# Attention's row totals: two partial sums folded into one on GpSimd, and four products in place of eight on TensorE

## The chip, the cores and the metric

The kernel runs on one core of a Trainium2 chip. A core has five engines with queues of their own: TensorE (PE; its weight loads are listed apart as PEld), VectorE (DVE), ScalarE (ACT), GpSimd (POOL) and SyncE (SP, which here only issues DMAs). They are tied together by semaphores: an instruction can raise one when it is done, and an engine can wait until one has reached a number. The metric is the time of one execution on the device in microseconds (us); lower is better.

## The reference

Two layers, each with a group normalisation in front and a residual around it. The change lies in the first, an attention over a 64x64 image with 2 batches and 4 heads of 64 channels:

```python
q = q.reshape(B * NUM_HEADS, DIM_HEAD_QK, HW).transpose(0, 2, 1)      # HW = 4096
attn = jnp.einsum('bnd,bdm->bnm', q, k) * SCALE + pos_embed_rel(q, height_rel, width_rel)
attn = jax.nn.softmax(attn, axis=-1)
out = jnp.einsum('bnm,bmd->bnd', attn, v)
...
x = x + _L0_conv_ref(_gn(x), ...)      # the attention
x = x + _L1_conv_ref(_gn(x), ...)      # a state-space layer with a scan over 4096 places
```

The softmax needs, for each query, the total of its exponentials over all 4096 keys; the output is divided by it.

## The kernel before, in words

Each head's 4096 queries are cut into 8 blocks of 512. There are 2 x 4 x 8 = 64 blocks, done one after the other. A block goes through its 4096 keys in 16 steps (`g` in the code); a step takes two tiles of 128 keys. Keys lie on the 128 partitions and queries along the columns, so a step's scores are two pieces of 128x512, side by side as 128x1024.

In each step TensorE computes the scores (lines 708, 709, 712) into one of two PSUM buffers, ScalarE takes the exponential of 128x1024 into one of four buffers of `probs` (line 471), TensorE multiplies these with the values two steps later (`weigh`, line 722), and GpSimd adds them to a running sum `p_sum` of 128x1024 (line 371; step 0 and 1 are added to each other, line 367). The scores of a step wait for the exponential two steps before, since they use its buffer. In eight of the sixteen steps (2, 5, 8 and 11 to 15) VectorE adds the width term to the scores (`add_width`, line 553) in place of TensorE's product on line 712.

Beside this, the maximum over the keys is prepared for the next block: TensorE computes another 32 products (`max_scores`, line 693) in steps 0 to 10, VectorE reduces each (`column_max`, line 533), and from these makes the maxima of the queries in step 11 (`query_max`: two row sums on line 541, a reduction on line 543), which ScalarE subtracts (line 445) and TensorE turns (`turn`, line 700). GpSimd computes two small differences for the next block (`low_parts`, line 342), before its sums of step 6 and of step 9. In the last block of a head TensorE makes the projections for the next head (lines 667 and 673) in place of the early maxima.

The end of a block is worked into the next one. `p_sum` then holds, for every query, 128 partitions times two halves of partial sums; it has two buffers, `sl`, for blocks in turn. In step 4 of the next block TensorE makes the totals (`totals`, lines 726 to 735): for each of 4 tiles of 128 queries two products with a column of ones, one for each half, accumulated in PSUM. The tile of `p_sum` is the stationary operand, so the result is one column. VectorE inverts the totals (`invert_totals`, line 566), TensorE spreads them over 64 partitions in step 5 (`spread`, line 741), VectorE normalises in step 6 (lines 571 and 574), and SP stores the block. The last block of a batch has no next one, and its totals come right after its last products.

Order and waits are written out by hand. `totals` waits for `sum_pool`, a semaphore that GpSimd raises with every sum. ScalarE also waits for `sum_pool` before it overwrites a buffer of `probs`, four steps later. GpSimd's first sum of a block waits for the totals of two blocks before (`total_mm`, line 366). At the start of a head, GpSimd's queue also issues three DMAs with the second half of the head's keys (`keys_over`, line 334) ahead of its first sum.

Of the kernel before, what the change touches and what calls it, by code (L numbers as in the profile page):

```python
# [12 lines left out]
ALU = mybir.AluOpType  # L13
# [5 lines left out]
P = 128  # L19
# [10 lines left out]
GK = 2  # L30
NG = NKT // GK
# [17 lines left out]
def stand_apart(e, passed):  # L49


    e.sem_inc(passed, 1)
# [46 lines left out]
def attention_layer(nc, x, x1, v_rows, w_qk, w_v, height_rel, width_rel, key_hot, row_hot, identity, group_mean):  # L99
# [16 lines left out]
    with ExitStack() as ctx:  # L116
        def sb(name, shape, dt=F32):
            return ctx.enter_context(nc.sbuf_tensor(name, shape, dt))

        def sem(name):  # L120
            return ctx.enter_context(nc.semaphore(name))
# [15 lines left out]
        p_sum = sb("a_p_sum", [P, 2, GK, QB])  # L137
# [13 lines left out]
        ones = sb("a_ones", [P, D])  # L151
# [9 lines left out]
        mi = ctx.enter_context(nc.psum_tensor("a_mi", [P, 512], F32))  # L161
# [8 lines left out]
        v_out = [sem(f"a_v_out{k}") for k in range(RP)]  # L170
        v_mm, v_act, add_dve = (sem("a_" + n) for n in ("v_mm", "v_act", "add_dve"))
        res_in, x1_out = ([sem(f"a_{n}{k}") for k in range(2)] for n in ("res_in", "x1_out"))
        ones_set, hot_in = sem("a_ones_set"), sem("a_hot_in")
        passed = t["passed"] = sem("a_passed")
        proj_mm, prep_act, prep_dve = (sem("a_" + n) for n in ("proj_mm", "prep_act", "prep_dve"))
# [4 lines left out]
        score_mm, exp_act, sum_pool, pv_mm, half_dve, oa_read, total_mm, rec_dve, spread_mm, norm_dve, out_dve, less_act = (  # L180
            sem("a_" + n) for n in ("score_mm", "exp_act", "sum_pool", "pv_mm", "half_dve", "oa_read", "total_mm",
                                    "rec_dve", "spread_mm", "norm_dve", "out_dve", "less_act"))

        EXP0, PV0, SUM0 = 2, RP, RP

        def exp_count(B, g):

            return EXP0 + B * NG + g + 1
# [25 lines left out]
        def unit_bank(u):  # L214
            return sc[:, (u % 4) // 2, u % 2, :]
# [9 lines left out]
        def main_blocks(e, body, first, last):  # L225

            body(0, 0, 0 if first else 2, 2)
            body(0, 1, 2, 2)
            with e.Fori(1, NB // 2 - 1) as ii:
                body(ii, 0, 2, 2)  # L230
                body(ii, 1, 2, 2)
            body(NB // 2 - 1, 0, 2, 1)
            body(NB // 2 - 1, 1, 2, 0 if last else 3)

        def all_heads(e, head):

            head(0, True, False)
            with e.Fori(1, HEADS - 1) as h:
                head(h, False, False)
            head(HEADS - 1, False, True)  # L240
# [71 lines left out]
        @block.gpsimd  # L312
        def _(pool):
            pool.dma_start(k_row[D:P, :], row_hot).then_inc(hot_in, 16)
            for half in range(2):
                pool.dma_start(x_twice[half * D:half * D + D, :], key_hot[:, 0:P]).then_inc(hot_in, 16)
            pool.dma_start(k_pos[D:P, :], key_hot).then_inc(hot_in, 16)
            nc.gpsimd.memset(ones[:, :], 1.0).then_inc(ones_set, 1)
            nc.gpsimd.memset(r_less[:, :, 0:D], 0.0).then_inc(ones_set, 1)
            pool.sem_inc(sum_pool, SUM0)  # L320
            with pool.Fori(0, BATCH) as b:

                def head(h, first, last):
                    H = b * HEADS + h

                    def keys_over(H, part, scored):

                        pool.wait_ge(prep_act, H * PREP_ACT + 8 * part + 8)
                        pool.wait_ge(prep_dve, H * PREP_DVE + 4 * part + 4)
                        pool.wait_ge(score_mm, scored)  # L330
                        stand_apart(pool, passed)
                        keys = slice(part * L // 2, (part + 1) * L // 2)
                        for dst, src in ((k_hl[0:D], k_pos[0:D]), (k_row[0:D], k_pos[0:D]), (k_hl[D:P], k_low)):
                            pool.dma_start(dst[:, keys], src[:, keys]).then_inc(k_in[part], 16)

                    def low_parts(B, i, sl, n, sums):

                        pool.wait_ge(sum_pool, SUM0 + sums)
                        pool.wait_ge(first_act, 3 * B + 2 + n)
                        stand_apart(pool, passed)  # L340
                        dst, src, r = ((m_lo, q_all, slice(0, D)), (m_w, w_all, slice(D, P)))[n]
                        nc.gpsimd.tensor_tensor(dst[r, sl, :], src[r, bass.ds(i * QB, QB)], m_hi[r, sl, :], ALU.subtract).then_inc(low_pool, 1)
                        pool.wait_ge(low_pool, 2 * B + 1 + n)

                    if first:
                        for part in range(2):
                            keys_over(H, part, H * NB * NG)
                        low_parts(H * NB, 0, 0, 0, H * NB * NG)
                        low_parts(H * NB, 0, 0, 1, H * NB * NG)

                    def body(ii, sl, before, after):
                        i = 2 * ii + sl
                        B = H * NB + i
                        for g in range(1, NG):
                            if after in (1, 2) and g in (Q_LOW_AT, W_LOW_AT):
                                low_parts(B + 1, i + 1, 1 - sl, (Q_LOW_AT, W_LOW_AT).index(g), B * NG + g)
                            if after == 3 and g in LEAD_LOW:
                                low_parts(B + 1, 0, 0, LEAD_LOW.index(g), B * NG + g)
                            if after == 3 and g == LEAD_KEYS:
                                keys_over(H + 1, 0, B * NG + NG // 2)  # L360
                            if before and isinstance(i, int) and i == 0 and g == 1:
                                keys_over(H, 1, B * NG)
                            pool.wait_ge(exp_act, exp_count(B, g))
                            if g == 1:
                                if before:
                                    pool.wait_ge(total_mm, B - 1)
                                nc.gpsimd.tensor_tensor(p_sum[:, sl, :, :], probs[:, 0, :, :], probs[:, 1, :, :],  # L367
                                                        ALU.add).then_inc(sum_pool, 2)
                            else:
                                pool.wait_ge(sum_pool, SUM0 + B * NG + g)  # L370
                                nc.gpsimd.tensor_tensor(p_sum[:, sl, :, :], p_sum[:, sl, :, :], probs[:, g % RP, :, :],  # L371
                                                        ALU.add).then_inc(sum_pool, 1)

                    main_blocks(pool, body, first, last)

                all_heads(pool, head)

        @block.scalar
# [246 lines left out]
        def _(pe):  # L625
# [4 lines left out]
            with pe.Fori(0, BATCH) as b:  # L630
# [4 lines left out]
                for u in range(V_UNITS):  # L635
                    if u >= 4:
                        pe.wait_ge(v_act, b * V_UNITS + u - 3)
                    for tile in range(2):
                        keys = slice((2 * u + tile) * P, (2 * u + tile + 1) * P)
                        for k in range(KT):  # L640
                            mm = nc.tensor.matmul(unit_bank(u)[:, tile * C:(tile + 1) * C], xn[:, k, keys], w_val[:, k, :],
                                                  start=(k == 0), stop=(k == KT - 1))
# [4 lines left out]
                def head(h, first, last):  # L647
# [77 lines left out]

                    def totals(done, sl, heights):

                        pe.wait_ge(sum_pool, SUM0 + done * NG)
                        pe.wait_ge(rh_dve, heights)
                        pe.wait_ge(out_dve, done - 1)  # L730
                        for qt in range(QT):
                            for j in range(GK):
                                mm = nc.tensor.matmul(mi[:, qt:qt + 1], p_sum[:, sl, j, qt * P:(qt + 1) * P], ones[:, 0:1],
                                                      start=(j == 0), stop=(j == GK - 1))
                        mm.then_inc(total_mm, 1)

                    def spread(done):
# [17 lines left out]
                    def body(ii, sl, before, after):  # L755
# [16 lines left out]
                        for g in range(NG):  # L772
# [23 lines left out]
                            if before and g == TOTAL_AT:  # L796
                                totals(B, 1 - sl, B + 2 if near else B + 1)
# [16 lines left out]
                        if not after:  # L814
                            for g in (NG - 2, NG - 1):
                                weigh(B, g)
                            totals(B + 1, sl, B + 1)
                            spread(B + 1)
# [640 lines left out]
```

## Time and profile before

| what | value |
|---|---|
| median of 3 runs | 6314.74 us (6306.82 to 6329.73) |
| profiled execution, its own time | 6312.16 us |
| its span, first to last instruction | 6310.1 us |
| mean granted clock of TensorE | 0.957 of full |
| TensorE busy | 5748.7 us (91%) |
| VectorE busy | 4411.5 us (70%) |
| GpSimd busy | 3985.0 us (63%) |
| ScalarE busy | 2973.3 us (47%) |

Times in the profile are in microseconds from the first instruction. A span's clock is a share of 2.4 GHz: 1.00 is 2.4 GHz, 0.50 is 1.2 GHz. The attention fills the span from about 90 to 4045 us; the second layer follows. Where a row ends in a bracket, it gives how long the engine was idle ahead of it, and which instruction ended that.

### The profile page before, as it was taken

To read this page: it belongs to the slowest core of one execution; us is meant where nothing else is said; L and a number is where in the kernel's file an instruction comes from. 1 tells how busy PE (TensorE), PEld (TensorE's weight loads), DVE (VectorE), ACT (ScalarE), POOL (GpSimd) and SP (SyncE) were. 2 spreads that over 40 slices of the span, in tenths; PEclk is the share of its full clock that TensorE was granted. 3 is DMA by queue.
4 is the path that set the end of the run, shared out by engine and by line. 5 is a ranking of instruction groups with operands and counts; after the bars stand their busy time and mean duration, and the time that the engine had idled before them with its cause. 6 is when DMAs were issued, how large, how long until landed. Compare 5 with 4: busy or idle time off the path is not lost. (4 is left out here: it accounts for less than half of the span.)

```text
span 6310.1 us, 70489 instructions
## 1 busy us (share of the span) xinstructions
PE 5748.7 (91%) x19792; PEld 2778.5 (44%) x19792; DVE 4411.5 (70%) x5001; ACT 2973.3 (47%) x4432; POOL 3985.0 (63%) x1787
## 2 busy tenths in 40 slices
PE   6999999999997899999999999789999999999997
PEld 4455544554554555455454445433333333333332
DVE  3765675665664476566566566368888888988889
ACT  2444444444443344444444444256655656555563
POOL 0765665675666266566566566446777666776666
PEclk8999999999999799999999999889999999999999
DMA  3001000000000200100100100212222222222222
GB/s 100 4 5 25 13 5 17 21 5 17 21 5 32 56 6 5 32 6 3 34 4 5 31 7 5 79 47 72 76 78 75 74 67 79 84 75 73 72 72 72
DMA packets 148140, 246.12 MB, mean 39 GB/s; under 512 B 53776, under 2 KB 54544, under 8 KB 143392
## 3 DMA queue, kind: packets, MB, share of 16 engines
q1 hardware_dynamic: 143568, 214.41, 11.5%
q0 software_dynamic: 4240, 27.86, 2.1%
q8 instruction: 139, 2.28, 0.2%
q14 instruction: 193, 1.58, 0.1%
HBM read 191.35 MB, written 25.69 MB: 34 GB/s over the span
## 5 line engine op out<-in xcount | busy, mean ns | idle before, releaser
L371 POOL TENSOR_TENSOR a_p_sum<-a_p_sum,a_probs 128x1024 f32<-128x1024 f32 x896 | 2136.4, 2384 | 1108.7 <-ACT a_probs L471 1073.8
L471 ACT ACTIVATE a_probs<-a_scores 128x1024 f32<-128x1024 f32 x1024 | 1043.0, 1025 | 2008.7 <-DVE a_scores L553 1057.4
L533 DVE TENSOR_REDUCE a_col_max<-a_mx 128x8 f32<-128x512 f32 x2048 | 1349.3, 686 | 635.3 <-PE a_mx L693 629.6
L1082 POOL TENSOR_TENSOR m_work<-m_du,m_work 128x1024 f32<-128x1024 f32 x512 | 1212.2, 2378 | 565.8 <-DVE m_work L1231 453.0
L1256 DVE TENSOR_TENSOR_SCAN m_work<-m_da,m_state,m_work 128x512 f32<-128x512 f32 x1024 | 1255.6, 1267 | 101.9 <-ACT m_da L1182 90.9
L722 PE MATMUL a_oa<-a_probs,a_v 128*64 128x512 f32 x4096 | 1123.4, 627 | 9.7 <-DVE a_weighed L562 9.3
L1352 PE MATMUL m_yp<-m_work,m_ident 128*128 128x512 f32 x2048 | 1060.2, 642 | 0.0
L708 PE MATMUL a_scores<-a_m_lo,a_k_hl 128*128 128x512 f32 x2048 | 933.8, 456 | 108.3 <-ACT a_probs L471 106.3
L693 PE MATMUL a_mx<-a_k_pos,a_m_hi 128*128 128x512 f32 x2048 | 859.2, 448 | 90.2 <-DVE a_col_max L533 56.9
L709 PE MATMUL a_scores<-a_m_pos,a_k_row 128*128 128x512 f32 x2048 | 818.3, 400 | 0.0
L1182 ACT ACTIVATE m_da<-m_delta,m_a_neg 128x512 f32<-128x512 f32 x1024 | 680.8, 683 | 241.1 <-DVE m_work L1256 237.9
L708 PEld LDWEIGHTS a_scores<-a_m_lo,a_k_hl 128*128 128x128 f32 x2048 | 391.0, 191 | 791.9 <-ACT a_probs L471 491.5
L553 DVE TENSOR_TENSOR a_scores<-a_scores,a_w 128x1024 f32<-128x1024 f32 x448 | 544.1, 1226 | 266.9 <-PE a_scores L709 266.6
L1231 DVE TENSOR_TENSOR m_work<-m_work,m_cb 128x1024 f32<-128x1024 f32 x512 | 616.9, 1205 | 117.5 <-DVE m_work L1256 62.3
L693 PEld LDWEIGHTS a_mx<-a_k_pos,a_m_hi 128*128 128x128 f32 x2048 | 399.0, 195 | 410.9 <-DVE a_col_max L533 328.7
L1352 PEld LDWEIGHTS m_yp<-m_work,m_ident 128*128 128x128 f32 x2048 | 358.8, 195 | 387.0 <-issue 386.7
L712 PE MATMUL a_scores<-a_m_w,a_x_twice 128*128 128x512 f32 x1152 | 458.3, 398 | 0.0
L1345 PE MATMUL m_cb<-m_bc,m_pick 64*128 64x512 f32 x512 | 260.1, 508 | 185.7 <-DVE m_work L1231 170.3
L709 PEld LDWEIGHTS a_scores<-a_m_pos,a_k_row 128*128 128x128 f32 x2048 | 393.9, 192 | 53.5 <-issue 5.7
L1345 PEld LDWEIGHTS m_cb<-m_bc,m_pick 64*128 64x128 f32 x512 | 96.0, 187 | 600.4 <-DVE m_work L1231 340.6
L722 PEld LDWEIGHTS a_oa<-a_probs,a_v 128*64 128x64 f32 x4096 | 205.1, 136 | 315.3 <-issue 271.0
L367 POOL TENSOR_TENSOR a_p_sum<-a_probs 128x1024 f32<-128x1024 f32 x64 | 152.3, 2379 | 201.7 <-ACT a_probs L471 201.7
(142 smaller groups left out, 5068.2 us busy)
## 6 DMA issues: line engine op xcount, KB each, us to landing
m_work<-b_rows SPq DMA_DIRECT2D x512, 256.0 KB, 3.2
a_xn<-x SPq DMA_DIRECT2D x2, 4096.0 KB, 16.6
v_rows<-a_probs SPq DMA_DIRECT2D x128, 64.0 KB, 1.8
a_v<-v_rows SPq DMA_DIRECT2D x16, 512.0 KB, 4.8
a_k_hl<-a_k_pos POOLq DMA_DIRECT2D x16, 512.0 KB, 4.7
a_k_row<-a_k_pos POOLq DMA_DIRECT2D x16, 512.0 KB, 7.1
a_k_hl<-a_q POOLq DMA_DIRECT2D x16, 512.0 KB, 9.2
a_x_res<-x SPq DMA_DIRECT2D x64, 128.0 KB, 2.8
```

The costliest lines, as they stand in the source:

```text
L371: nc.gpsimd.tensor_tensor(p_sum[:, sl, :, :], p_sum[:, sl, :, :], probs[:, g % RP, :, :], ALU.add).then_inc(sum_pool, 1)
L471: nc.scalar.activation(probs[:, g % RP, :, :], sc[:, g % 2, :, :], ACT.Exp).then_inc(exp_act, 1)
L533: nc.vector.tensor_reduce(col_max[:, qt, c * 8:(c + 1) * 8], mx[:, k % 2, :].rearrange("p (y x) -> p y x", x=WW), AX.X, ALU.max).then_inc( ...
L693: nc.tensor.matmul(mx[:, k % 2, :], m_hi[:, sl, qt * P:(qt + 1) * P], k_pos[:, c * 512:(c + 1) * 512], start=True, stop=True).then_inc(mx_ ...
L708: nc.tensor.matmul(sc[:, g % 2, j, :], k_hl[:, keys], m_lo[:, sl, :], start=True, stop=False)
L709: mm = nc.tensor.matmul(sc[:, g % 2, j, :], k_row[:, keys], m_pos[:, sl, kt // (NKT // 2), :], start=False, stop=not width)
L722: mm = nc.tensor.matmul(oa[j * D:(j + 1) * D, :], v_all[:, g * GK + j, :], probs[:, g % RP, j, :], start=(g == 0), stop=(g == NG - 1))
L1082: nc.gpsimd.tensor_tensor(h[:, st % HR, :, :], du[:, q, 2 * pair:2 * pair + 2, :], b_all[:, st % BR, :].unsqueeze(1).to_broadcast([P, 2, T ...
L1182: nc.scalar.activation(da[:, da_bank(i, q), :], delta[:, q, 2 * pair + j, :], ACT.Exp, scale=a_neg[:, 2 * pair + j, n:n + 1]).then_inc(da_ ...
L1231: nc.vector.tensor_tensor(hc[:, slot % CR, :, :], h[:, slot % HR, :, :], cb[:, :].unsqueeze(1).to_broadcast([P, 2, T]), ALU.mult).then_inc ...
L1256: nc.vector.tensor_tensor_scan(h[:, st % HR, j, :], da[:, da_bank(i, q), :], h[:, st % HR, j, :], state[:, k, n:n + 1], ALU.mult, ALU.add) ...
L1352: mm = nc.tensor.matmul(yp[:, j, :], ident[:, :], hc[:, slot, j, :], start=(n == 0), stop=(n == NS - 1))
```

## The change

GpSimd adds, after its last sum of a block, the second half of `p_sum` onto the first half. It waits for its last sum, does this addition of 128x512, raises a new semaphore `fold_pool`, and waits until that is raised. `totals` waits for `fold_pool` in place of `sum_pool` and makes one product for each of the 4 tiles of queries, from the first half, in place of two.

```diff
+        fold_pool = sem("a_fold_pool")
...
                                 nc.gpsimd.tensor_tensor(p_sum[:, sl, :, :], p_sum[:, sl, :, :], probs[:, g % RP, :, :],
                                                         ALU.add).then_inc(sum_pool, 1)
+                        pool.wait_ge(sum_pool, SUM0 + B * NG + NG)
+                        nc.gpsimd.tensor_tensor(p_sum[:, sl, 0, :], p_sum[:, sl, 0, :], p_sum[:, sl, 1, :], ALU.add).then_inc(fold_pool, 1)
+                        pool.wait_ge(fold_pool, B + 1)
+                        stand_apart(pool, passed)
...
-                        pe.wait_ge(sum_pool, SUM0 + done * NG)
+                        pe.wait_ge(fold_pool, done)
                         pe.wait_ge(rh_dve, heights)
                         pe.wait_ge(out_dve, done - 1)
                         for qt in range(QT):
-                            for j in range(GK):
-                                mm = nc.tensor.matmul(mi[:, qt:qt + 1], p_sum[:, sl, j, qt * P:(qt + 1) * P], ones[:, 0:1],
-                                                      start=(j == 0), stop=(j == GK - 1))
+                            mm = nc.tensor.matmul(mi[:, qt:qt + 1], p_sum[:, sl, 0, qt * P:(qt + 1) * P], ones[:, 0:1], start=True, stop=True)
                         mm.then_inc(total_mm, 1)
```

`stand_apart` raises a semaphore that nothing waits for.

## Rows read from the trace of the kernel before

**Rows 1.** The page: busy time, share of the span and instructions of each engine.

```profile
PE 5748.7 (91%) x19792; PEld 2778.5 (44%) x19792; DVE 4411.5 (70%) x5001; ACT 2973.3 (47%) x4432; POOL 3985.0 (63%) x1787
```

**Rows 2.** Attention: from:to, length, busy PE PEld DVE ACT POOL (count), clock, DMA, GB/s.

```profile
1500.00:2000.00 500.00, 470.25 (x1998) 251.07 (x1996) 310.13 (x411) 212.85 (x284) 327.10 (x150) 0.98 0.06 14
```

**Rows 3.** Waits over the attention: us in total, times, longest us.

```profile
PE a_scores L708 <- ACT a_probs L471: 106.3, 56, 2.2
PE a_mx L693 <- DVE a_col_max L533: 56.9, 144, 0.6
...
ACT a_probs L471 <- POOL a_p_sum L371: 2.5, 1, 2.5
ACT a_probs L471 <- POOL a_p_sum L367: 2.0, 1, 2.0
```

**Rows 4.** Order of time around the totals and behind TensorE's long stop: start, us, instruction.

```profile
428.31 1.03 ACT L471 ACTIVATE a_probs<-a_scores 128x1024 f32<-128x1024 f32 x1 [0.58 <-PE a_scores L712]
...
433.23 1.95 PE L733 MATMUL a_mi<-a_ones,a_p_sum 128*128 128x1 f32 x16
435.04 0.48 PE L708 MATMUL a_scores<-a_m_lo,a_k_hl 128*128 128x512 f32 x1
...
462.31 0.50 PE L708 MATMUL a_scores<-a_m_lo,a_k_hl 128*128 128x512 f32 x1 [1.91 <-ACT a_probs L471]
```

**Rows 5.** All of line 733: count, ns min/median/max, first and last start (one block, then all).

```profile
L733 PE MATMUL a_mi<-a_ones,a_p_sum x16: 250/250/271, 433.2 to 434.9; 128*128 128x1 f32 x16
...
L733 PEld LDWEIGHTS a_mi<-a_ones,a_p_sum x1024: 186/192/192, 211.0 to 4042.7; 128*128 128x128 f32 x171
```

**Rows 6.** Order of time on GpSimd: a block's end, the next block, a head's start.

```profile
466.07 9.79 POOL L371 TENSOR_TENSOR a_p_sum<-a_p_sum,a_probs 128x1024 f32<-128x1024 f32 x4 [1.27 <-ACT a_probs L471]
477.48 2.38 POOL L367 TENSOR_TENSOR a_p_sum<-a_probs 128x1024 f32<-128x1024 f32 x1 [1.62 <-ACT a_probs L471]
482.43 4.85 POOL L371 TENSOR_TENSOR a_p_sum<-a_p_sum,a_probs 128x1024 f32<-128x1024 f32 x2 [2.57 <-ACT a_probs L471]
...
628.20 2.37 POOL L367 TENSOR_TENSOR a_p_sum<-a_probs 128x1024 f32<-128x1024 f32 x1 [2.89 <-ACT a_probs L471]
```

**Rows 7.** GpSimd's additions and differences by line: count, ns min/median/max, first and last start.

```profile
L371 POOL TENSOR_TENSOR a_p_sum<-a_p_sum,a_probs x896: 2341/2384/2530, 153.2 to 4038.7; 128x1024 f32<-128x1024 f32 x180
...
L342 POOL TENSOR_TENSOR a_m_w<-a_w,a_m_hi x64: 1262/1292/1297, 108.4 to 3975.8; 64x512 fp32r<-64x512 f32 x64
```

**Rows 8.** What leads to the stop before 462.31, in order of time; then lines 541, 533.

```profile
450.20 2.38 POOL L371 TENSOR_TENSOR a_p_sum<-a_p_sum,a_probs 128x1024 f32<-128x1024 f32 x1 [2.07 <-ACT a_probs L471]
454.30 4.89 POOL L371 TENSOR_TENSOR a_p_sum<-a_p_sum,a_probs 128x1024 f32<-128x1024 f32 x2
456.18 3.29 DVE L541 TENSOR_TENSOR a_row_sum<-a_rh,a_col_max 64x256 f32<-64x256 f32 x2
459.84 2.35 DVE L553 TENSOR_TENSOR a_scores<-a_scores,a_w 128x1024 f32<-128x1024 f32 x2
...
L541 DVE TENSOR_TENSOR a_row_sum<-a_rh,a_col_max x128: 417/793/2498, 133.9 to 3979.9; 64x256 f32<-64x256 f32 x128
...
L533 DVE TENSOR_REDUCE a_col_max<-a_mx x2048: 672/691/694, 108.9 to 3978.4; 128x8 f32<-128x512 f32 x187
```

**Rows 9.** Stretches as in rows 2: behind the totals, and from totals to totals.

```profile
379.30:380.30 1.00, 1.00 (x4) 0.81 (x3) 0.00 (x0) 0.00 (x0) 0.00 (x0) 0.50 0.00 0
...
3847.10:3848.10 1.00, 1.00 (x4) 0.81 (x3) 0.00 (x1) 0.00 (x0) 0.00 (x0) 0.50 0.00 0
...
321.00:377.00 56.00, 53.29 (x219) 28.48 (x217) 38.30 (x51) 23.74 (x33) 38.34 (x18) 0.97 0.02 5
377.00:433.20 56.20, 53.18 (x218) 28.29 (x216) 38.30 (x50) 23.65 (x33) 38.32 (x18) 0.97 0.02 5
433.20:488.30 55.10, 51.99 (x219) 27.49 (x217) 38.31 (x51) 23.77 (x33) 38.41 (x18) 1.00 0.02 5
```

**Rows 10.** Order of time on TensorE at the end of the first batch.

```profile
2018.76 1.95 PE L733 MATMUL a_mi<-a_ones,a_p_sum 128*128 128x1 f32 x16 [0.90 <-POOL a_p_sum L371]
```

## The prediction

> **What bounds the kernel now.** I read the page first, then a table by stretch, the waits of each engine, and the order of time over one block and its neighbours. The page has TensorE at 5748.7 us of 6310.1 [rows 1]. That is a mean over two layers, so the next look is by stretch: 500 us in the middle of the attention have TensorE busy for 470 us at a granted clock of 0.98, GpSimd for 327, VectorE for 310 and ScalarE for 213 [rows 2]. The change touches the attention alone, from about 90 to 4045 us, so I stay there.
>
> A busy TensorE is not yet a bound, so I look at what it waits for. Over the attention its two long waits are 106.3 us for ScalarE's exponentials (56 times, near one in each block, at most 2.2 us) and 56.9 us for VectorE's column maxima (144 times, at most 0.6 us) [rows 3]. In the order of time the first is one stop of 1.91 us late in a block, ahead of the scores of step 13 [rows 4]. So a block is TensorE's work plus these stops. Saved time counts if nothing between the totals and the long stop holds still, and if the stop doesn't grow.
>
> The totals stand at step 4 of the next block. The sixteen records shown start at 433.23 us, and the next product, of the scores, starts at 435.04 [rows 4]: 1.81 us in which TensorE serves one column of output at a time. Ahead of them nothing is missing: the following scores, of step 5, need the exponential of step 3, which ended at 429.34 [rows 4]. TensorE goes on at once when the totals are shorter.
>
> **The change part by part.**
>
> *The four products removed.* The trace shows 1024 weight loads and 1024 products on this line, 64 times 16, so a product of 128x1 in f32 is two records of each [rows 5]. A load lasts 0.192 us and a product 0.250 us, but they overlap: sixteen take 1.81 us to the next product, 0.113 us each. Four products fewer are 8 records, 0.905 us. Of the 64 groups two stand at the ends of batches (below), so 62 x 0.905 = 56 us. The ends of this: if part of 1.81 us is a start that four products pay too, the saving is smaller. Going by the first and last record (433.2 and 434.9 [rows 5]), 15 spacings in 1.67 us are 0.111 us each, and 62 x 8 x 0.111 = 55 us. I take 56.
>
> *Does it arrive at the block's end?* What is late after the totals is the chain to the stop, and I followed it back. The scores of step 13 wait for the exponential of step 11 [rows 4]. That waits for VectorE's width additions (459.84), which stand behind the query maxima and the two row sums, 3.29 us from 456.18. The row sums end 0.3 us after two of GpSimd's sums (454.30 to 459.19). Those stand behind a low part and a sum at 450.20 for which GpSimd had waited 2.07 us on ScalarE, for the exponential of step 8 [rows 8]. That one follows scores which TensorE computes after the totals. So every link moves ahead by the same 0.9 us, and the stop keeps its length. VectorE's reciprocal waits for the totals and moves up with them.
>
> *The sum that GpSimd adds.* One addition, 128x512 f32 from two inputs in SBUF, per block, 64 in all. Its form isn't in the trace. From above it is bounded by the sum of twice the columns, 2.384 us; from below by the low part with as many columns on 64 partitions, 1.292 us [rows 7]. It has the latter's column count, so I take 1.29 us, with 0.1 us for its two waits: 1.4 us a block. It lies beside other work. GpSimd does steps 12 to 15 without a gap, 9.79 us from 466.07 to 475.86, then waits 1.62 us for an exponential before the next block's first sum, and 2.57 us before the second [rows 6]. A fold of 1.4 us ends before 477.3, ahead of the first sum at 477.48. With 2.5 us the first sum would be 0.9 us late, and the next gap takes that. ScalarE has waited for a sum of GpSimd for 4.5 us in the whole attention [rows 3], and TensorE's totals come a whole 12 us after the sums are done (475.86 [rows 6] and 488.3, the end of the last stretch in [rows 9]). So it costs nothing. If the cover were gone, at most 1.4 x 62 = 87 us would be there to lose.
>
> *The added wait.* GpSimd stops after its fold until that is done. Queued behind it is the next block's first sum, and at a head's start three DMAs of the second half of the keys, after which GpSimd waits 2.89 us for its first sum at 628.20 [rows 6]. They go out 1.4 us later; their data are wanted at step 8 of that block, about half of its 55 us on. Nothing on SP's queue moves.
>
> *The two tails.* After the last block of a batch nothing covers the fold: TensorE waits 0.90 us for GpSimd's last sum, then its totals take 1.95 us [rows 10], and inversion, spread, store and the next batch's load follow. There the fold adds 1.4 and the shorter totals give 0.95 back: +0.45 us, twice, +1 us.
>
> *The clock.* Nine times the granted clock was 0.50, that is 1.2 GHz, in the microsecond after the scores behind the totals began; the first and the last are shown, and a stretch without a fall at 1.00 [rows 9]. In each, the engine had just done 1.81 us of products of one column. From totals to totals, a stretch with that fall lasts 56.2 us where a clean one takes 55.1 [rows 9]: 1.1 us, so 10 us for nine. After the stops of 0.6 us I find no fall; after the one of 1.9 us there is one in some blocks (the stretch of 56.0 us [rows 9]). Totals of 0.9 us lie nearer to the first. I take 8 of the 10 us as gained, with 0 and 10 as ends. Falls after the long stop of step 13 stay, but shift against the blocks: within 10 us to either side.
>
> **Sum** against the profiled execution, 6312.16 us (its span 6310.1): -56 + 1 - 8 = -63, so 6249. The median of the runs before, 6314.74, is 2.6 us above that execution, so I say 6251 for a median. Runs of one kernel spread from 6307 to 6330, and about 0.5%, 32 us, is what tells a change here from none: faster means below 6283.
>
> **The rivals.**
>
> 1. *The stop takes the gain.* If the exponential of step 11 were tied to an engine that doesn't move ahead, the 1.91 us would become 2.8. GpSimd could do that, as its sums (12 to 15, and 9 with 10) run without gaps. For it: the row sums do end with GpSimd's sums [rows 8]. Against: between the totals and these sums GpSimd waits 2.07 us for ScalarE [rows 8], so it has time to spare there and moves with TensorE. Time: 6314.7 + 1 - 8, about 6308; halfway, 6283.
>
> 2. *The clock falls in more blocks.* A block is 54.1 us long after the change, and where the stop lands against the falls is new. A block with one fall after the stop lasts 56.0 us against 55.1 [rows 9], 0.9 us; in all 62 that would be 56, less what is paid now (one of the three stretches in [rows 9] has it: up to 19). 6314.7 - 55 + 37 to 56 is about 6305. For it: falls come in some blocks and not in others with the same instructions. Against: nothing in the change makes TensorE idle longer anywhere, and a rise from some to all is a long way.
>
> 3. *Slower: the fold holds up VectorE.* VectorE's row sum of 64x256 takes 0.417 us at best and 2.498 at worst [rows 8], and the long ones lie under a sum of GpSimd: an addition of VectorE with both inputs in SBUF stands still while GpSimd reads. If the fold fell on such instructions at a place where TensorE waits for VectorE, it would cost up to its length, 1.3 us x 62 = 81: 6314.7 - 55 + 81 = 6341. It decides from 0.9 us a block. Against: the place. In the microseconds of the fold (475.9 to 477.3) VectorE runs column maxima, and these read PSUM and take 672 to 694 ns, whatever GpSimd does [rows 6, 8]; the row sums come at step 11.
>
> The Trainium skill, "SBUF — State Buffer", section "Who interferes with whom", states this as a rule: a VectorE instruction with two SBUF inputs contends with a GpSimd one that reads SBUF, and one with at most a single SBUF input doesn't. The trace agrees on both halves, 2.498 against 0.417 us and 672 to 694 ns [rows 8]. By that rule alone the change would cost where it meets a row sum, and nothing where I put the fold.
>
> 4. *Half a gain.* The group of totals has a start of its own that stays, and the clock gives nothing: 6270 to 6283.
>
> **How the numbers follow.** The forecast has 0.82 (its own range 6236 to 6264), the stop 0.06, the clock 0.04, the slower case 0.04, half a gain 0.04. Faster: 0.82 + 0.04 = 0.86; same: 0.06 + 0.04 = 0.10; slower 0.04. The range goes down to 6230 (-56, all 10 of the clock, and 10 more of falls after the stop, with some spread of the runs) and up to 6284, the edge of half a gain.
>
> **What would show it.** Right: the totals' line has 512 records, and the scores after it start 0.9 us after its first; the distance of totals in clean blocks is 54.1 us; GpSimd's line of the fold has 64 rows near 1.29 us, and its idle time ahead of the block's first sum shrinks by 1.4 us (1.62 us where [rows 6] shows it); the stop at step 13 is still 1.9 us. Wrong: a stop of 2.8 us, ScalarE waiting for GpSimd for more than a few us, row sums longer than before, or more blocks at a clock of 0.97 than of 1.00. The second layer's length must not change.

## The result and the profile after

The changed kernel takes 6246.03 us (median of 4 runs, 6232.30 to 6248.38) against 6315.19 us of the kernel before in the same comparison (4 runs, 6306.82 to 6329.73): 69 us less, a ratio of 0.9896 with a 95% interval of 0.9877 to 0.9916. The profiled execution took 6244.85 us, with a span of 6242.7 and a mean granted clock of 0.958.

The page of the changed kernel, busy us by engine, answers to [rows 1]:

```profile
PE 5682.7 (91%) x19280; PEld 2704.1 (43%) x19280; DVE 4410.7 (71%) x5001; ACT 2974.9 (48%) x4432; POOL 4072.1 (65%) x1851
```

TensorE has 512 records of products fewer (two for each product, as in the prediction) and 66 us less to do; GpSimd is 87 us busier, 82 of them its 64 folds of 1.285 us. Its waits over the attention (us in total, times, longest) answer to [rows 3]:

```profile
PE a_scores L713 <- ACT a_probs L476: 105.4, 56, 2.0
PE a_mx L698 <- DVE a_col_max L538: 56.2, 144, 0.6
...
ACT a_probs L476 <- POOL a_p_sum L368: 3.9, 2, 2.0
ACT a_probs L476 <- POOL a_p_sum L372: 1.6, 1, 1.6
```

The 56 long stops are what they were, 1.9 us each, and ScalarE waits for GpSimd for 5.5 us in place of 4.5. Two views by instruction come next. The first groups by line, as [rows 5] and [rows 7] do (count, ns min/median/max, first and last start):

```profile
L737 PE MATMUL a_mi<-a_ones,a_p_sum x512: 250/250/271, 211.1 to 3968.2; 128*128 128x1 f32 x171
L375 POOL TENSOR_TENSOR a_p_sum<-a_p_sum x64: 1260/1285/1293, 198.7 to 3966.1; 128x512 f32<-128x512 f32 x64
...
L546 DVE TENSOR_TENSOR a_row_sum<-a_rh,a_col_max x128: 416/793/2500, 132.2 to 3906.8; 64x256 f32<-64x256 f32 x128
```

The second is the order of time over one block of the changed kernel (start, us, instruction, idle time ahead and its end), then a batch's tail. It answers to [rows 4], [rows 6], [rows 8] and [rows 10]:

```profile
417.03 1.28 POOL L375 TENSOR_TENSOR a_p_sum<-a_p_sum 128x512 f32<-128x512 f32 x1
418.71 2.38 POOL L368 TENSOR_TENSOR a_p_sum<-a_probs 128x1024 f32<-128x1024 f32 x1 [0.41 <-ACT a_probs L476]
423.52 4.85 POOL L372 TENSOR_TENSOR a_p_sum<-a_p_sum,a_probs 128x1024 f32<-128x1024 f32 x2 [2.42 <-ACT a_probs L476]
429.36 1.05 PE L737 MATMUL a_mi<-a_ones,a_p_sum 128*128 128x1 f32 x8
430.27 0.49 PE L713 MATMUL a_scores<-a_m_lo,a_k_hl 128*128 128x512 f32 x1
...
445.45 2.38 POOL L372 TENSOR_TENSOR a_p_sum<-a_p_sum,a_probs 128x1024 f32<-128x1024 f32 x1 [1.95 <-ACT a_probs L476]
449.53 4.90 POOL L372 TENSOR_TENSOR a_p_sum<-a_p_sum,a_probs 128x1024 f32<-128x1024 f32 x2
451.40 3.31 DVE L546 TENSOR_TENSOR a_row_sum<-a_rh,a_col_max 64x256 f32<-64x256 f32 x2
455.08 2.35 DVE L558 TENSOR_TENSOR a_scores<-a_scores,a_w 128x1024 f32<-128x1024 f32 x2
457.55 0.79 PE L713 MATMUL a_scores<-a_m_lo,a_k_hl 128*128 128x512 f32 x1 [1.92 <-ACT a_probs L476]
...
1986.95 1.26 POOL L375 TENSOR_TENSOR a_p_sum<-a_p_sum 128x512 f32<-128x512 f32 x1
1988.27 1.05 PE L737 MATMUL a_mi<-a_ones,a_p_sum 128*128 128x1 f32 x8 [2.23 <-POOL a_p_sum L375]
```

From the first totals to the next scores there are now 0.91 us where [rows 4] has 1.81. The fold, 1.28 us, fills the idle time that GpSimd had ahead of a block's first sum: 0.41 us of 1.62 are left, and the 2.4 us ahead of the second sum are still there. The chain of [rows 8] (a GpSimd sum that had waited 1.95 us for ScalarE, two more sums, the row sums under them, the width additions, the stop) has the same links and lengths, only earlier behind the totals. Only in the tail does TensorE wait for the fold.

**Where the time went.** The starts of the 64 groups of totals cut the span into pieces that hold the same work in both kernels. The second column from the right is what the prediction's terms make of each piece, without its term for the clock: 0.905 us for each shorter group, 1.4 for each fold in a tail.

| piece (count) | before, us | after, us | expected | found |
|---|---|---|---|---|
| inner blocks (46) | 2551.8 | 2511.8 | -41.6 | -40.0 |
| last block of a head (8) | 497.3 | 487.5 | -7.2 | -9.8 |
| change of head (6) | 503.8 | 485.1 | -5.4 | -18.7 |
| tails of the batches (2) | 67.7 | 68.7 | +1.0 | +1.0 |
| change of batch (1) | 209.5 | 203.2 | -0.9 | -6.3 |
| last totals and second layer (1) | 2269.0 | 2275.3 | -0.9 | +6.3 |

The start, up to the first totals, is 0.1 us longer; in all the pieces give -67.4 us. The inner blocks are of two kinds, with and without a fall of TensorE's clock. Before, 26 took 55.04 us (median) and 20 with a fall 56.04 (mean); after, 21 took 54.16 and 25 with a fall 55.01. Windows of the changed kernel show it, in the columns of [rows 2] and as an answer to [rows 9]: a block without a fall, one with it, the fall, two changes of head, the second layer.

```profile
375.20:429.40 54.20, 51.09 (x211) 26.57 (x209) 38.25 (x50) 23.70 (x32) 39.66 (x19) 1.00 0.02 5
429.40:484.40 55.00, 52.29 (x211) 27.10 (x209) 38.27 (x50) 23.81 (x33) 39.61 (x19) 0.97 0.02 5
457.60:461.00 3.40, 3.40 (x8) 1.40 (x8) 1.23 (x1) 3.35 (x9) 2.36 (x1) 0.50 0.00 0
...
1497.50:1576.60 79.10, 71.35 (x375) 40.61 (x373) 45.98 (x66) 36.53 (x48) 42.99 (x25) 0.98 0.26 57
3474.50:3557.40 82.90, 75.17 (x374) 42.98 (x372) 45.91 (x66) 36.45 (x48) 42.84 (x25) 0.92 0.25 55
...
3967.40:6242.70 2275.30, 2044.60 (x4312) 785.24 (x4312) 1915.01 (x1690) 1287.58 (x2154) 1510.15 (x641) 0.95 0.25 76
```

The same windows of the kernel before: a fall behind the long stop, the same two changes of head, the second layer.

```profile
351.63:355.04 3.41, 3.41 (x14) 2.15 (x11) 1.06 (x1) 3.22 (x7) 2.13 (x2) 0.50 0.00 0
...
1518.50:1601.50 83.00, 75.10 (x383) 42.77 (x381) 45.95 (x66) 36.41 (x48) 41.59 (x24) 0.94 0.24 55
3531.80:3621.60 89.80, 82.18 (x383) 46.24 (x381) 45.96 (x66) 36.51 (x48) 41.52 (x24) 0.85 0.24 51
...
4041.10:6310.10 2269.00, 2039.04 (x4320) 784.77 (x4320) 1914.42 (x1691) 1287.59 (x2154) 1504.72 (x641) 0.95 0.25 76
```

By the trace's records of the granted clock, every fall in an inner block is 3.41 us at 0.50, before and after, as in the two windows shown. Counted by these, in the inner blocks: before, 7 falls about 2 us behind the start of the totals and 13 behind the long stop; after, none behind the totals and 25 behind the long stop. In time the two nearly cancel: 20 x 1.00 = 20 us before, 25 x 0.85 = 21 after.

At the changes of head 15 falls became 6, and the time at 0.50 went from 78.5 us to 41.0. In both kernels TensorE stops there for ScalarE, 3.4 us in each of the six, and a fall begins in this stop or within 1 us behind it every time; in the waits of the changed kernel it is this line:

```profile
PE a_mx L698 <- ACT a_m_hi L394: 20.2, 6, 3.4
```

The kernel before has a fall 2 to 4 us behind the totals in five of the six as well, and one 48 us behind them in four; the changed kernel has neither. Over the profiles of these two kernels and of the first runs below, up to the changed kernel again, the length of the six goes with their time at 0.50: 480.0 and 480.8 us with 30.7 us of it, 484.5 and 485.1 with 41.0, 493.6 with 61.4, 502.2 with 71.7 and 503.8 with 78.5. The clock of the two that are shown is 0.98 and 0.92 against 0.94 and 0.85, and TensorE is busy 4 to 7 us less there for 8 records fewer. In the whole span the clock stood at 0.50 for 546 us before and for 519 after.

### The profile page after: what moved, and what is told of

The parts are those of the page before. It is cut to its first block and busy times, and to the rows that moved or that the text cites. A ratio compares the mean times of both kernels' runs of the same rounds, so it can differ in the third digit from the quotient of the medians.

```text
span 6242.7 us, 69657 instructions
## 1 busy us (share of the span) xinstructions
PE 5682.7 (91%) x19280; PEld 2704.1 (43%) x19280; DVE 4410.7 (71%) x5001; ACT 2974.9 (48%) x4432; POOL 4072.1 (65%) x1851
## 5 line engine op out<-in xcount | busy, mean ns | idle before, releaser
L713 PE MATMUL a_scores<-a_m_lo,a_k_hl 128*128 128x512 f32 x2048 | 934.6, 456 | 107.4 <-ACT a_probs L476 105.4
L1315 PE MATMUL m_wk<-m_x_in,m_w_uz 128*128 128x512 f32 x512 | 251.3, 616 | 5.7 <-ACT m_x_in L1110 5.7
```

The lines of the kernel that those rows point to most:

```text
L713: nc.tensor.matmul(sc[:, g % 2, j, :], k_hl[:, keys], m_lo[:, sl, :], start=True, stop=False)
```

## Experiments

The theory: TensorE's order bounds a block, so each of the 8 records left out is worth 0.113 us wherever it stands, and the fold is free because it lies in GpSimd's idle time. The rivals: the fold costs something that a larger gain hides; the stop of step 13 or the clock, and not the records, made the difference.

**The fold alone**: the fold goes to a buffer of its own, and the totals keep eight products.

```diff
-  nc.gpsimd.tensor_tensor(p_sum[:, sl, 0, :], p_sum[:, sl, 0, :], p_sum[:, sl, 1, :], ALU.add)
+  nc.gpsimd.tensor_tensor(p_fold[:, :], p_sum[:, sl, 0, :], p_sum[:, sl, 1, :], ALU.add)
...
-  mm = nc.tensor.matmul(mi[:, qt:qt + 1], p_sum[:, sl, 0, ...], ones[:, 0:1], start=True, stop=True)
+  for j in range(GK):
+      mm = nc.tensor.matmul(mi[:, qt:qt + 1], p_sum[:, sl, j, ...], ones[:, 0:1], start=(j == 0), stop=(j == GK - 1))
```

> GpSimd's addition and its waits as in the changed kernel, but written to a tile of its own; TensorE makes all eight products, from both halves as they were, and waits for the addition. Theory (all of the gain is TensorE's four products, the addition lies in GpSimd's idle time): as before, 6315 us plus 2.8 us for the two ends of batches, between 6305 and 6330, ratio 0.998 to 1.003; the distance of totals in a clean block 55.0 us; the falls of the clock 2.2 us behind the totals are there again. Rival (the addition holds up VectorE or ScalarE): 0.5 to 1.3 us a block, 6345 to 6395. Rival (part of the 69 us came from another order of GpSimd's work, not from TensorE): below 6295.

Measured: 6304.97 us (12 runs) against 6302.74, ratio 1.000 (0.9989 to 1.0012), so the fold costs between -7 and +8 us. Its line, by count and ns, and a window behind a group of totals:

```profile
L376 POOL TENSOR_TENSOR a_p_fold<-a_p_sum x64: 1260/1283/1295, 201.2 to 4043.2; 128x512 f32<-128x512 f32 x64
```

```profile
805.10:807.00 1.90, 1.90 (x6) 1.36 (x5) 0.69 (x1) 0.00 (x0) 0.00 (x0) 0.50 0.00 0
```

With eight products the falls behind the totals are back (clock 0.50 in the window), 26 inner blocks of 46 take 55.06 us, and the changes of head take 502.2 us, with 16 falls. So what the clock does differently after the change goes with the products, not with the fold.

**The four products alone**: no fold, and so the second half of the sums is left out of the totals.

```diff
-  pool.wait_ge(sum_pool, SUM0 + B * NG + NG)
-  nc.gpsimd.tensor_tensor(p_sum[:, sl, 0, :], p_sum[:, sl, 0, :], p_sum[:, sl, 1, :], ALU.add).then_inc(fold_pool, 1)
...
-  pe.wait_ge(fold_pool, done)
+  pe.wait_ge(sum_pool, SUM0 + done * NG)
```

> Four products and no addition on GpSimd; TensorE waits for GpSimd's last sum as before. Left out: the second half of the keys' sums in the totals, so the output is scaled. Theory (TensorE's products carry the gain): the changed kernel's 6246 us less the 2.8 us of the two ends, 6243, between 6230 and 6255; the distance of totals in a clean block 54.1 us, no fall of the clock 2.2 us behind the totals. Rival (the addition costs something that the gain hides): 6200 to 6225. Rival (the gain needs the addition): 6290 or more.

Measured: 6222.07 us (6213.89 to 6233.60), ratio 0.9876 (0.9859 to 0.9893): under the theory's 6230 to 6255, and inside the range of the rival by which the gain hides a cost of the fold. The inner blocks are the changed kernel's to 1.5 us (2510.3), the tails 2.8 us shorter, the changes of head 4. The largest difference lies where no edit reaches, in the second layer, 19 us shorter than in the profile after:

```profile
3955.80:6211.90 2256.10, 2023.27 (x4312) 777.29 (x4312) 1914.74 (x1691) 1287.92 (x2154) 1509.99 (x641) 0.96 0.24 76
```

In-block, then, the fold costs nothing here either. The 20 to 24 us between the medians go with the clock: this profile has 437 us at 0.50 where the one after has 519, and at the same mean clock the two kernels take about the same time. Without the fold, single runs took 6220.76 us at 0.964 and 6233.60 at 0.962; the changed kernel, run again below, took 6218.85 and 6227.47. So these runs don't bear the rival out. Why the runs without the fold had the higher clock, 0.962 to 0.965 against 0.956 to 0.964, stays open.

**Four folds and eight folds** in place of one: three or seven more additions of the same form go to a spare buffer, and the totals wait for all.

```diff
+  nc.gpsimd.tensor_tensor(p_fold[:, 0, :], p_sum[:, sl, 0, :], p_sum[:, sl, 1, :], ALU.add).then_inc(fold_pool, 1)
...
+  pool.wait_ge(fold_pool, 4 * B + 3)
...
-  pe.wait_ge(fold_pool, done)
+  pe.wait_ge(fold_pool, 4 * done)
```

> The changed kernel with four additions of 128x512 at a block's end in place of one (three go to a tile of their own that nobody reads), 3 x 1.35 = 4.0 us more on GpSimd in each block. Theory (GpSimd has idle time before ScalarE needs it): the next block's first sum starts 3.6 us late, the gap of 2.4 us behind it takes most of that, ScalarE waits for GpSimd no longer than before, and the time rises by the two ends of batches alone, 2 x 4.0 = 8 us: 6254, between 6240 and 6268. Rival (GpSimd is already at its limit after one addition): up to 4.0 us a block, 62 x 4.0 = 248 us: 6490.

> As the run with four additions, but eight: 7 x 1.35 = 9.5 us more on GpSimd in each block than the changed kernel. Theory: the first sum of the next block starts about 9 us late and ends near 430 us where the exponential of step 4, which needs its buffer, would begin near 428: now ScalarE waits, 1 to 3 us a block in the inner blocks, and what follows is late. 6246 + 19 (two ends) + 62 x 1 to 3 = 6327 to 6451: slower than before. Rival (GpSimd's idle time takes that too): 6265 to 6280. Rival (GpSimd is at its limit after one addition): 6246 + 62 x 9.5 = 6835.

Measured: four folds 6245.21 us, ratio 0.9908 (0.9889 to 0.9928), which is the changed kernel's time; inner blocks 2510.0 us, the two tails 79.2 in place of 68.7. Eight folds 6329.10 us, ratio 1.0047 (1.0029 to 1.0064). GpSimd's order of time with four folds shows where the slack was:

```profile
419.64 2.40 POOL L369 TENSOR_TENSOR a_p_sum<-a_probs 128x1024 f32<-128x1024 f32 x1 [0.41 <-POOL a_p_sum L381]
422.11 7.28 POOL L373 TENSOR_TENSOR a_p_sum<-a_p_sum,a_probs 128x1024 f32<-128x1024 f32 x3
431.43 2.40 POOL L373 TENSOR_TENSOR a_p_sum<-a_p_sum,a_probs 128x1024 f32<-128x1024 f32 x1 [2.04 <-ACT a_probs L482]
```

The first sums come late and run together, and four sums on GpSimd waits 2.04 us for ScalarE as ever. With eight folds the waits (us, times, longest) have a new line:

```profile
ACT a_probs L486 <- POOL a_p_sum L369: 219.6, 54, 7.0
```

ScalarE needs a buffer of probabilities that GpSimd hasn't added yet; the inner blocks take 2556.4 us, 0.97 more each. So four folds fit and eight don't, and the limit that comes first is ScalarE's buffer, not the totals.

**The changed kernel again.**

> The changed kernel once more, for an interval of its own on the chip of the next three runs. Theory (the four products give 55 us, the rest of the first result was the clock in places that move from run to run): ratio 0.988 to 0.993, 44 to 75 us under the kernel before on this chip. Rival (the 69 us of the first result were all of the change): 0.989 with little spread, and the same falls of the clock in the same blocks.

Measured: 6241.90 us (6218.85 to 6257.48) against 6306.46, ratio 0.9900 (0.9878 to 0.9922). Inner blocks 2512.4 us (20 of 54.15, 26 of 55.00), changes of head 484.5, second layer 2267.8. The balance of the falls and the gain at the changes of head repeat; the second layer's +6.3 us doesn't.

**One product with all the columns**: the totals come out spread over 64 partitions, so the spread is left out and VectorE inverts 64x512.

```diff
-  for qt in range(QT):
-      mm = nc.tensor.matmul(mi[:, qt:qt + 1], p_sum[:, sl, 0, qt * P:(qt + 1) * P], ones[:, 0:1], start=True, stop=True)
+  mm = nc.tensor.matmul(mi[0:D, :], ones[:, :], p_sum[:, sl, 0, :], start=True, stop=True)
...
-  nc.vector.reciprocal(rec[:, :], mi[:, 0:QT]).then_inc(rec_dve, 1)
+  nc.vector.reciprocal(rec[:, :], mi[0:D, :]).then_inc(rec_dve, 1)
```

> A further step on the same path: the ones are the stationary operand (128x64) and the folded sums of 128x512 the moving one, so one product gives the totals already on 64 partitions; the spread's four products go, and VectorE inverts 64x512 in place of 128x4. Theory (TensorE's time around the totals is worth its length): two records of about 0.25 us in place of eight of 0.113 us save 0.4 us, the spread another 0.96 us: 62 x 1.36 = 84 us under the changed kernel, 6150 to 6175, distance of totals 52.7 us. VectorE pays: the inversion is 0.18 us now, and some 0.7 us if it goes through its columns as the other instructions of 64x512 do; it had 1 to 2 us idle there. Rival (the inversion is slower than one column in a cycle, several us, and TensorE waits for the column maxima behind it): nothing gained or slower, 6250 to 6400.

Measured: 6434.49 us, ratio 1.0222 (1.0200 to 1.0243), above the rival's range too. Its reciprocal by line, TensorE's wait for the column maxima (from 200 to 4000 us), and TensorE's order of time:

```profile
L571 DVE RECIPROCAL a_rec<-a_mi x64: 3348/3350/3350, 212.7 to 4155.8; 64x512 f32<-64x512 f32 x64
```

```profile
PE a_mx L698 <- DVE a_col_max L538: 177.9, 181, 2.4
```

```profile
442.96 1.02 PE L736 MATMUL a_mi<-a_p_sum,a_ones 128*64 128x512 f32 x2
443.91 0.50 PE L713 MATMUL a_scores<-a_m_lo,a_k_hl 128*128 128x512 f32 x1
...
447.97 0.75 PE L698 MATMUL a_mx<-a_k_pos,a_m_hi 128*128 128x512 f32 x1 [2.39 <-DVE a_col_max L538]
```

The reciprocal of 512 columns takes 3.35 us (of 4 columns 0.183), VectorE's column maxima stand behind it, and TensorE stops for 2.39 us: VectorE has no such slack at step 4. In the five inner blocks without a fall this costs 1.4 us (55.56 against 54.16), some 64 us for 46 blocks and half of the 131 that they lose; the other half comes with the falls, 67 of them in the other 41 blocks, which take 57.7. The product itself saves nothing either: 0.95 us to the next one, as the four products of one column.

**The low parts a step earlier.** The row sums ahead of the stop are slow under two sums of GpSimd (3.31 us for two in the profile after); with its differences in front of steps 5 and 8 the sums end sooner.

```diff
-        Q_LOW_AT, W_LOW_AT = 6, 9
+        Q_LOW_AT, W_LOW_AT = 5, 8
```

> The changed kernel with GpSimd's two small differences moved one step ahead: before its sums of step 5 and 8 (where it waited 3 and 2 us for ScalarE) in place of 6 and 9. Theory (the stop ahead of the scores of step 13 is set by GpSimd's sums of steps 9 and 10, under which VectorE's row sums stand still): these sums end about 1.2 us earlier, the row sums end with them, and the stop shrinks from 1.9 to 0.7 us: 56 x 1.2 = 67 us under the changed kernel, 6165 to 6200, distance of totals near 53.0 us. Rival (the row sums are long on their own, or the stop hangs on another link): no change, 6235 to 6260.

Measured: 6195.47 us (6179.06 to 6205.02), ratio 0.9825 (0.9803 to 0.9846). The wait ahead of step 13 falls from 105.4 us:

```profile
PE a_scores L713 <- ACT a_probs L476: 71.8, 56, 1.3
```

The row sums' median falls from 793 to 423 ns. The stop is 0.6 us shorter, where 1.2 were expected. With stops of 1.3 us no inner block has a fall any more: all 46 take 53.5 us. Of the 50 us that these blocks give, 29 are the shorter stop (53.52 against 54.16) and 21 the falls. The second layer, untouched, takes the longest time of all the profiles, 2289.2 us:

```profile
3904.20:6193.40 2289.20, 2058.62 (x4312) 790.57 (x4312) 1915.09 (x1690) 1287.62 (x2154) 1509.11 (x641) 0.94 0.24 75
```

**Both of these**, the one product and the earlier low parts:

```diff
-        Q_LOW_AT, W_LOW_AT = 6, 9
+        Q_LOW_AT, W_LOW_AT = 5, 8
...
+  mm = nc.tensor.matmul(mi[0:D, :], ones[:, :], p_sum[:, sl, 0, :], start=True, stop=True)
```

> Both further steps together, the direct totals and the earlier small differences. Theory (they act at different places of one path): 84 + 67 = 151 us under the changed kernel, 6080 to 6115, distance of totals near 51.6 us. Rival (what the direct totals bring is taken back at the stop, since VectorE has more to do): not below the better of the two alone.

Measured: 6437.18 us, ratio 1.0240 (1.0207 to 1.0273), no better than the one product alone. In the 16 inner blocks without a fall the shorter stop does arrive, 54.91 us against 55.56. The other 30 have 55 falls and take 59.6, and TensorE's wait for the column maxima, 177.9 us with the one product alone, has grown (from 200 to 4000 us):

```profile
PE a_mx L698 <- DVE a_col_max L538: 244.9, 216, 2.4
```

Why the falls and these waits are more here isn't shown.

**The sum behind the row sums**: as the low parts a step earlier, and GpSimd holds its sum of step 10 until VectorE's row sums are done.

```diff
+                            if after in (1, 2) and g == 10:
+                                pool.wait_ge(sum_dve, 2 * B + 4)
+                                stand_apart(pool, passed)
```

> The run with the early small differences, and GpSimd's sum of step 10 waits until VectorE's two row sums are done. Theory (what is left of the stop, 1.28 us, is the row sums standing still under the sum of step 10, which starts at 391.85, 0.45 us before them, and ends at 394.23): they take 2 x 0.42 us in place of 2.67, the chain to the exponential of step 11 moves ahead by 1.8 us, and the stop of 1.28 us goes; 56 x 1.28 = 72 us under the 6195 us of that run, 6110 to 6145, distance of totals near 52.2 us. Rival (the sums, now later, hold up ScalarE at step 14, or the width addition of step 12 takes the place of the stop): half or none of it, 6160 to 6210.

Measured: 6098.12 us (6082.33 to 6110.20) against 6299.19, ratio 0.9671 (0.9652 to 0.9689): below the 6110 to 6145 expected, and the fastest kernel here. The row sums by line, and in order of time with the sum that waited for them:

```profile
L549 DVE TENSOR_TENSOR a_row_sum<-a_rh,a_col_max x128: 416/420/423, 133.1 to 3776.5; 64x256 f32<-64x256 f32 x128
```

```profile
385.19 0.87 DVE L549 TENSOR_TENSOR a_row_sum<-a_rh,a_col_max 64x256 f32<-64x256 f32 x2
386.32 2.38 POOL L375 TENSOR_TENSOR a_p_sum<-a_p_sum,a_probs 128x1024 f32<-128x1024 f32 x1 [2.25 <-DVE a_row_sum L549]
```

Two row sums take 0.87 us in place of 3.31, the stop is gone from the list of waits, and an inner block takes 51.7 us, 1.8 less than before this edit. That is more than the stop of 1.3: TensorE's wait ahead of the turn of the maxima shrinks with it, from 31.1 us in all to 10.3. GpSimd gives 2.25 us for it and isn't missed. Windows of an inner block, and of a fall at a change of head:

```profile
458.00:510.00 52.00, 51.48 (x200) 25.86 (x201) 31.82 (x44) 23.56 (x32) 38.52 (x19) 1.00 0.02 6
...
2456.80:2480.69 23.89, 20.79 (x46) 11.56 (x46) 9.05 (x14) 6.44 (x10) 7.55 (x6) 0.50 0.10 27
```

The second shows the price: falls of 13.65 or 23.89 us, which begin in the 3.4 us stop for ScalarE or within 0.6 us behind it. With them the changes of head have 116 us at 0.50 and take 512.7 us against 485.1.

**Eight products again, without the stop**: the kernel before with the two edits of the last one.

> The kernel before (eight products, no addition at a block's end) with the same two edits to GpSimd's order: the small differences before steps 5 and 8, and the sum of step 10 behind the row sums. Theory (four products are 56 us of TensorE's own time, wherever the stop is): 56 us over the run with the addition, four products and the same order, within 45 to 70. Rival (the four products were worth something only because they moved the stop and the falls of the clock): under 30 us between the two.

Measured: 6142.44 us (6131.13 to 6146.83), ratio 0.9745 (0.9727 to 0.9764), 44 us above the last kernel, just under the 45 to 70 of the theory. In the inner blocks the four products are worth 45.2 us, 0.98 each: 0.88 where there is no fall (52.62 against 51.74), and four falls behind the totals that are back, of 1.2 us each. At the changes of head the kernel with eight is 21 us shorter (491.6, with 51 us at 0.50). So the records' worth doesn't depend on the stop; what the clock does at the changes of head goes either way.

## Why the prediction came out right

The forecast was 6251 us and the median is 6246; against the profiled executions it said -63 and they differ by -67. The reasons, in the prediction's order:

- *The four products removed*, 62 x 0.905 = 56 us: right. Inner blocks without a fall are 0.88 us shorter (55.04 to 54.16), and in a kernel without the stop eight products cost the same 0.88 in such a block.
- *Does it arrive at the block's end?* Right: the same links, the stop at 1.9 us, clean blocks at 54.16 us against the 54.1 forecast. That the chain to the stop runs through GpSimd's sums and VectorE's row sums was argued before; the kernels with earlier low parts and with a sum held back show it: the fewer sums lie over the row sums, the shorter the stop, and with none it is gone. The Trainium skill, "SBUF — State Buffer", section "Who interferes with whom", has it that a VectorE instruction with two SBUF inputs contends with a GpSimd one that reads SBUF; the runs agree, 416 to 423 ns with no sum beside it against up to 2500 under one. The other half that the prediction took from there, on at most a single SBUF input, that section limits to instructions outside VectorE's 2-port modes.
- *The sum that GpSimd adds*, at no cost: right, and the size too (1.285 us, 1.29 said). The fold alone measured 0 (-7 to +8), four are hidden as well inside the blocks, and only eight show there. I had the first gap as cover and the second in reserve; the four folds show that GpSimd's queue carries a delay of 5 us over several steps until the next wait for ScalarE.
- *The two tails*, +1: +1.0.
- *The clock*, -8: this is the term that was wrong in its place, though not in its size: the pieces leave 12 us to the clock (-67.4 against -55.0). The falls behind the totals did go. They were more than the "nine" counted: the records of the kernel before have eleven about 2 us behind the totals and, at changes of head, four more at 4 us. But the step "Falls after the long stop of step 13 stay, but shift against the blocks" failed: in the inner blocks they became 25 from 13, so these blocks got nothing of the 8 (20 us of falls before, 21 after). The second rival, falls in more blocks, was thus half true, and one sign that I had named as "wrong" is there: 25 inner blocks with a fall against 21 without. It was cheap because such a block costs only 0.85 us more than one without, and the 12 more of these are balanced by the 7 that went.
- In its place stands a gain that I had no term for: the six changes of head, -18.7 us where 6 shorter groups give -5.4. Their 13 us go with 37.5 us less at a clock of 0.50; 17 of these are five falls behind the totals, of the kind that the prediction had counted elsewhere. That the total came so near rests partly on these 13 standing in for the 8, and so far it was luck.
- *The second layer must not change*: it didn't by the edit, but its length is 2253 to 2289 us over the profiles, and 2269 to 2275 between the two compared here. It goes with the clock too: 0.50 was granted for 188 to 189 us in the two shortest and for 270 in the longest. One profiled execution is no measure of a change under some 20 us here; the pieces of the attention are.
- One sum of the prediction is off: halfway between the forecast and its first rival is 6280 us, not 6283. Nothing hangs on it.

What stays open: why a shorter group of totals makes falls behind a stop of the same 1.9 us more frequent. The runs show that the products decide it and the fold doesn't (14 such falls in the inner blocks with the fold alone, 23 with the four products alone), not by what way. What sets the length of the falls at the changes of head is open as well: in the kernels with the stop the eight products have the longer time at 0.50 there, in those without it the four.

## What to carry over

Instructions on the engine whose order sets the time are worth their spacing in the trace (0.113 us a record here) as long as the chain to its next stop starts behind them; check that by following the stop back to where some engine waited for the one that gets faster. Work for an engine with gaps is free up to the sum of the gaps before the next wait that counts, and a run with several copies of it measures that room. And a stop that stays is the next thing to look at: two edits that kept GpSimd's sums away from two row sums were worth twice the change itself, here 6242 to 6098 us (the kernel before took 6306 and 6299 beside them).

## What the hardware showed that was not expected

- A reciprocal on VectorE took 3.35 us for 64x512 and 0.183 for 128x4, where a product of two inputs of 64x512 took 0.68.
- A product of 128x512 in f32 with 64 columns of stationary operand keeps TensorE for 0.95 us, as much as the four of one column (0.91 to the next product).
- A fall at a change of head can last long after what led to it: the one of 23.89 us shown above began in a stop of 3.38 us, and behind the stop TensorE had no gap over 0.36 us in it. Inner blocks with waits of up to 1.3 us stay at 1.00.
- In the inner blocks of the two kernels compared, every fall lasts 3.41 us, but its cost differs: 1.20 us behind the totals (56.24 against 55.04), 0.93 behind the long stop before the change (55.97), 0.85 behind it after. All are under 1.7 us, an estimate of what half the clock takes from 3.41 us of work.
- The second layer, the same instructions in every kernel, varies by 36 us between profiles, with TensorE busy for 2021 to 2059 us of it; over the twelve profiles it is some 0.4 us longer for each us at a clock of 0.50.
